# First attention of an eight-stage kernel: a new order by half block, layer norms on GpSimd, the softmax division moved into the rows of the result

### Which function is being tuned?

```python
def _layernorm(x, axis=-1, eps=1e-05):
    m = jnp.mean(x, axis=axis, keepdims=True)
    v = jnp.var(x, axis=axis, keepdims=True)
    return (x - m) / jnp.sqrt(v + eps)
...
    def _L0_attn_ref(x, wq, bq, wk, bk, wv, bv, wo, bo):
...
        scale = jnp.asarray(K_DIM ** 0.5, x.dtype)
        Q = x @ wq + bq
        K = x @ wk + bk
        V = x @ wv + bv
        scores = jnp.einsum('bqk,bsk->bqs', Q, K) / scale
...
        mask = col <= row + 1
        scores = jnp.where(mask, jnp.asarray(-1000000000.0, scores.dtype), scores)
        attn = jax.nn.softmax(scores, axis=-1)
        out = jnp.einsum('bqs,bsk->bqk', attn, V)
        return out @ wo + bo
...
    x = x + _layernorm(_L0_attn_ref(_layernorm(x, axis=-1), L0_attn_wq, ...), axis=-1)
    x = x + _layernorm(_L0_ffn_ref(_layernorm(x, axis=-1), ...), axis=-1)
    x = x + _layernorm(_L1_attn_ref(...)); x = x + _layernorm(_L1_ffn_ref(...))
    x = x + _layernorm(_L2_attn_ref(...)); x = x + _layernorm(_L2_ffn_ref(...))
    x = x + _layernorm(_L3_attn_ref(...)); x = x + _layernorm(_L3_ffn_ref(...))
    return x
```

### Which lines change?

PE no longer handles a whole block in phases. In one pass of the loop it transposes the probabilities of block n, half by half, and between them computes the scores of block n+1, the values of n+1, queries and keys of n+2 and the transposed x of n+2. The statistics of x are taken for block n+3, and GpSimd instead of VectorE does both normalisations (the lines of `pre_normalise` and `post_normalise`, now called with the GpSimd engine). The probabilities go undivided into the products; the reciprocal of the row sums multiplies the result's rows, in the four instructions that also add the output bias. The semaphore of the three projections is split in three. The mathematics are the same.

```diff
@@ -764,86 +764,106 @@
...
-        nmax, total, inv = sb("neg_max", [128, 2, 2]), sb("total", [128, 2, 2]), sb("inv_total", [128, 2, 2])
+        nmax, total, inv = sb("neg_max", [128, 2, 2]), sb("total", [128, 2, 2, 2]), sb("inv_total", [128, 2, 2, 2])
...
+                def queries_keys(n):
                     pe.wait_ge(xnT_done, n + 1)
                     wait(pe, q_done, n)
-                    pe.matmul(A[:, :], w["L0a_wq"][:, :], xnT[:, s, :], start=True, stop=True).then_inc(proj_full, 1)
+                    pe.matmul(A[:, :], w["L0a_wq"][:, :], xnT[:, n % 2, :], start=True, stop=True).then_inc(q_full, 1)
                     wait(pe, k_done, n)
-                    pe.matmul(B[:, :], w["L0a_wk"][:, :], xnT[:, s, :], start=True, stop=True).then_inc(proj_full, 1)
+                    pe.matmul(B[:, :], w["L0a_wk"][:, :], xnT[:, n % 2, :], start=True, stop=True).then_inc(k_full, 1)
+
+                def values(n):
+                    pe.wait_ge(xnT_done, n + 1)
                     wait(pe, v_done, n)
                     for t in range(tiles):
...
+                def scores_of(n, b):
+                    pe.wait_ge(q_done, n + 1)
+                    pe.wait_ge(k_done, n + 1)
+                    wait(pe, pT_done, 2 * n + b - 1)
+                    for h in range(2):
+                        at = b * SEQ + h * 128
+                        ins = pe.matmul(by_half(S[b])[:, h, :], qT[:, n % 2, at:at + 128],
+                                        kT[:, n % 2, b * SEQ:b * SEQ + SEQ], start=True, stop=True)
+                    ins.then_inc(s_full, 1)
+
+                def prob_transpose(n, b):
+                    pe.wait_ge(exp_done, 2 * n + b + 1)
+                    for k in range(2):
+                        for h in range(2):
+                            ins = pe.transpose(S[b][:, k * SEQ + h * 128:k * SEQ + h * 128 + 128],
+                                               prob[:, b, h, k * 128:k * 128 + 128], core.ident[:, :])
+                    ins.then_inc(pt_full, 1)
+
+                def outputs(n, b):
+                    pe.wait_ge(pT_done, 2 * n + b + 1)
+                    if b == 0:
+                        pe.wait_ge(v_done, n + 1)
+                        wait(pe, oT_done, n)
+                    for k in range(2):
+                        ins = pe.matmul(by_half(O)[:, b, :], v[:, n % 2, 2 * b + k, :], probT[:, b, k, :],
+                                        start=k == 0, stop=k == 1)
+                    ins.then_inc(o_full, 1)
 
...
                 def body(n, s, first, last):
-                    pe.wait_ge(q_done, n + 1)
-                    pe.wait_ge(k_done, n + 1)
-                    for b in range(2):
-                        if not first:
-                            pe.wait_ge(pT_done, 2 * n + b - 1)
-                        for h in range(2):
-                            at = b * SEQ + h * 128
-                            ins = pe.matmul(by_half(S[b])[:, h, :], qT[:, s, at:at + 128],
-                                            kT[:, s, b * SEQ:b * SEQ + SEQ], start=True, stop=True)
-                        ins.then_inc(s_full, 1)
+                    prob_transpose(n, 0)
                     if not first:
                         result(n - 1)
-                    pre_transpose(n + 1, 1 - s)
                     if not last:
-                        project(n + 1, 1 - s)
-                    pe.wait_ge(v_done, n + 1)
-                    for b in range(2):
-                        pe.wait_ge(p_done, 2 * n + b + 1)
-                        for k in range(2):
-                            for h in range(2):
-                                ins = pe.transpose(S[b][:, k * SEQ + h * 128:k * SEQ + h * 128 + 128],
-                                                   prob[:, b, h, k * 128:k * 128 + 128], core.ident[:, :])
-                        ins.then_inc(pt_full, 1)
-                    for b in range(2):
-                        pe.wait_ge(pT_done, 2 * n + b + 1)
-                        if b == 0:
-                            wait(pe, oT_done, n)
-                        for k in range(2):
-                            ins = pe.matmul(by_half(O)[:, b, :], v[:, s, 2 * b + k, :], probT[:, b, k, :],
-                                            start=k == 0, stop=k == 1)
-                        ins.then_inc(o_full, 1)
-
-                pre_transpose(0, 0)
+                        pre_transpose(n + 2)
+                        values(n + 1)
+                    outputs(n, 0)
+                    if not last:
+                        scores_of(n + 1, 0)
+                    prob_transpose(n, 1)
+                    if n + 2 < count:
+                        queries_keys(n + 2)
+                    outputs(n, 1)
+                    if not last:
+                        scores_of(n + 1, 1)
+
+                pre_transpose(0)
                 for signal, c in core.loaded(name):
                     pe.wait_ge(signal, c)
-                project(0, 0)
+                queries_keys(0)
+                values(0)
+                pre_transpose(1)
+                for b in range(2):
+                    scores_of(0, b)
+                queries_keys(1)
                 blocks(pe, count, body)
                 result(count - 1)
...
-                def qk(n, s):
+                    if n >= 2:
+                        eng.wait_ge(k_full, n - 1)
+                        eng.wait_ge(v_full, n - 1)
+                    eng.activation(core.xnT[:, :] if n == count else xnT[:, n % 2, :], T[:, :], ACT.Copy)\
+                        .then_inc(xnT_done, 1)
+
+                def qk(n):
                     wait(eng, s_full, 2 * n - 2)
-                    eng.wait_ge(proj_full, 3 * n + 1)
-                    eng.activation(qT[:, s, :], A[:, :], ACT.Identity, bias=w["L0a_bq"][:, :]).then_inc(q_done, 1)
-                    eng.wait_ge(proj_full, 3 * n + 2)
-                    eng.activation(kT[:, s, :], B[:, :], ACT.Identity, bias=w["L0a_bk"][:, :]).then_inc(k_done, 1)
                 def exps(n, b):
                     eng.wait_ge(max_done, 2 * n + b + 1)
+                    wait(eng, pt_full, 2 * n + b - 1)
                     for h in range(2):
                         ins = eng.activation(prob[:, b, h, :], scores[:, b, h, :], ACT.Exp, bias=nmax[:, b, h:h + 1],
-                                             accum_out=total[:, b, h:h + 1])
+                                             accum_out=total[:, n % 2, b, h:h + 1])
                     ins.then_inc(exp_done, 1)
 
+                def copy_probT(n, b):
+                    eng.wait_ge(pt_full, 2 * n + b + 1)
+                    wait(eng, o_full, 2 * n + b - 1)
+                    eng.activation(probT[:, b, :, :], by_half(S[b]), ACT.Copy).then_inc(pT_done, 1)
+
                 def body(n, s, first, last):
-                    copy_xnT(n + 1, 1 - s)
-                    exps(n, 0)
-                    exps(n, 1)
+                    copy_probT(n, 0)
                     if not last:
-                        qk(n + 1, 1 - s)
-                    for b in range(2):
-                        eng.wait_ge(pt_full, 2 * n + b + 1)
-                        if not first:
-                            eng.wait_ge(o_full, 2 * n + b - 1)
-                        eng.activation(probT[:, b, :, :], by_half(S[b]), ACT.Copy).then_inc(pT_done, 1)
+                        copy_xnT(n + 2)
+                    copy_probT(n, 1)
+                    if not last:
+                        exps(n + 1, 0)
+                    if n + 2 < count:
+                        qk(n + 2)
                     eng.wait_ge(o_full, 2 * n + 2)
                     wait(eng, y_full, n)
                     eng.activation(oT[:, :, :], by_half(O), ACT.Copy).then_inc(oT_done, 1)
-
-                copy_xnT(0, 0)
+                    if not last:
+                        exps(n + 1, 1)
+
+                copy_xnT(0)
                 for signal, c in core.loaded(name):
                     eng.wait_ge(signal, c)
-                qk(0, 0)
+                qk(0)
+                copy_xnT(1)
+                exps(0, 0)
+                qk(1)
+                exps(0, 1)
                 blocks(eng, count, body)
 
             @block.vector
             def _(dve):
-                def copy_v(n, s):
-                    dve.wait_ge(proj_full, 3 * n + 3)
+                def statistics(n):
+                    wait(dve, norms.xn_done, n - 1)
+                    if n == count:
+                        dve.wait_ge(norms.yn_free, 3)
+                    norms.pre_statistics(dve, n, n % 2)
+
+                def copy_v(n):
+                    dve.wait_ge(v_full, n + 1)
                     wait(dve, o_full, 2 * n - 2)
                     bias = w["L0a_bv"][:, :].rearrange("p (o f) -> p o f", o=1).to_broadcast([128, tiles, D])
-                    dve.tensor_tensor(v[:, s, :, :], by_tile(V), bias, ALU.add).then_inc(v_done, 1)
```

(128 more changed lines are left out.)

### Where does the old version spend its time?

The page is one execution under the profiler, slowest core; times in us unless marked ns, Lnnn a source line. Parts: engine busy times, 40 slices in busy tenths (PEclk is TensorE's granted clock), DMA queues, the critical chain, the costliest instruction groups (busy, mean ns, idle before and its releaser), DMA issues. The chain is left out here.

```text
span 2350.6 us, 47803 instructions
## 1 busy us (share of the span) xinstructions
PE 2151.4 (92%) x18404; PEld 1291.1 (55%) x18404; DVE 1391.1 (59%) x3738; ACT 1094.6 (47%) x1779; POOL 707.6 (30%) x1411
## 2 busy tenths in 40 slices
PE   6786999999997999997899969999969999899998
PEld 4533777777775444443566644444436666444443
DVE  6964566666665555553788856777648888212111
ACT  3432455455553444442477753333316777433332
POOL 2233233333332001001567630010135775201000
PEclk9997999999998999998799989999978999999999
DMA  2001000000000000001433300000023333000000
GB/s 64 1 8 51 3 3 3 3 3 3 3 3 16 1 0 1 0 0 50 117 103 100 110 27 0 1 1 1 1 83 111 101 103 94 2 5 9 5 9 9
DMA packets 55765, 70.94 MB, mean 30 GB/s; under 512 B 8258, under 2 KB 43394, under 8 KB 55010
## 3 DMA queue, kind: packets, MB, share of 16 engines
q1 hardware_dynamic: 54708, 66.68, 9.7%
q0 software_dynamic: 832, 1.21, 0.2%
HBM read 52.88 MB, written 14.68 MB: 29 GB/s over the span
## 5 line engine op out<-in xcount | busy, mean ns | idle before, releaser
L1294 DVE TENSOR_REDUCE L3a_neg_max<-L3a_R 128x4 f32<-128x1024 f32 x128 | 154.7, 1220 | 32.1 <-PE L3a_R L1098 31.5
L1294 DVE TENSOR_REDUCE L2a_neg_max<-L2a_R 128x4 f32<-128x1024 f32 x128 | 154.7, 1220 | 31.6 <-PE L2a_R L1098 31.0
L379 PE MATMUL L1f_Y<-L1f_hidden,ffn_weights 128*128 128x512 f32 x320 | 162.8, 598 | 1.1 <-ACT L1f_cwT L599 1.1
L503 DVE TENSOR_TENSOR L1f_hidden<-L1f_C,L1f_activated 128x512 f32<-128x512 f32 x128 | 88.5, 692 | 119.4 <-ACT L1f_activated L445 118.5
L445 ACT ACTIVATE L2f_activated<-L2f_G,zero 128x512 f32<-128x512 f32 (+1 forms) x104 | 71.4, 687 | 188.1 <-PE L2f_C L370 172.6
L1185 ACT ACTIVATE L2a_expT<-L2a_R,zero 128x1024 f32<-128x1024 f32 x128 | 140.0, 1112 | 36.2 <-PE L2a_R L1110 36.2
L1185 ACT ACTIVATE L3a_expT<-L3a_R,zero 128x1024 f32<-128x1024 f32 x128 | 140.0, 1112 | 34.7 <-PE L3a_R L1110 34.5
L445 ACT ACTIVATE L1f_activated<-L1f_G,ffn_weights 128x512 f32<-128x512 f32 x128 | 88.0, 687 | 145.4 <-PE L1f_C L370 145.1
L495 DVE SCALAR_TENSOR_TENSOR L3f_hidden<-L3f_U,ffn_weights,L3f_activated 128x512 f32<-128x512 f32 x32 | 23.8, 746 | 214.6 <-ACT L3f_activated L445 214.4
L363 PE MATMUL L1f_G<-L1f_xnT,ffn_weights 128*128 128x512 f32 x280 | 143.1, 596 | 0.0
L1516 PE MATMUL L1a_G<-L1a_3R_R_and_4z_u,L1a_R_and_u 64*64 64x72 f32 x3072 | 123.1, 226 | 19.2 <-DVE L1a_3R_R_and_4z_u L1761 18.8
(11 more groups left out here) (483 smaller groups left out, 4880.9 us busy)
## 6 DMA issues: line engine op xcount, KB each, us to landing
L2a_q_stack<-L2a_scratch SPq DMA_DIRECT2D x32, 288.0 KB
L2a_k_stack<-L2a_scratch SPq DMA_DIRECT2D x96, 96.0 KB
L3a_q_stack<-L3a_scratch SPq DMA_DIRECT2D x32, 288.0 KB
L3a_k_stack<-L3a_scratch SPq DMA_DIRECT2D x96, 96.0 KB
L2a_scratch<-L2a_parts SPq DMA_DIRECT2D x32, 192.0 KB, 3.4
L3a_scratch<-L3a_parts SPq DMA_DIRECT2D x32, 192.0 KB, 3.3
ffn_weights<-in_L1f_w SPq DMA_DIRECT2D x2, 1024.0 KB, 6.7
ffn_weights<-in_L3f_h SPq DMA_DIRECT2D x2, 1024.0 KB, 7.2
```

Source lines behind the costliest of these rows:

```text
L379: ins = pe.matmul(Y[:, :], w, hid[0:items[k].rows, items[k].buffer, :], start=j == 0, stop=j == len(down) - 1 and not more)
L503: ins = dve.tensor_tensor(out, C[b][0:it.rows, :], a, ALU.mult)
L1294: dve.tensor_reduce(nmax[:, n % 2, c // 4, c % 2, at:at + 4], src, AX.X, ALU.max, negate=True)\
```

### What were the times without the change?

| what | value |
|---|---|
| time, median of 3 runs | 2353.12 us (2346.35 to 2354.05) |
| the profiled execution: its own time, its span | 2352.59 us, 2350.6 us |
| first scores multiply of blocks 4, 5 and 6 on VectorE (L911) starts at | 69.15, 81.72, 94.29 us |
| last step of the first attention (the last addition to x, L237) | 124.54 us, lasts 1.26 us |
| first product of the next stage (L363) starts at | 127.16 us |
| busy from 20 to 110 us, of 90 us: PE, DVE, ACT, POOL | 68.7, 83.7, 40.7, 23.3 us |
| scores of one half block on VectorE, three instructions in a row (L911, L913, L914) | 0.68, 0.69, 0.69 us |
| exponentials of one half block on ScalarE (L873), first start to last end | 71.31 to 72.41 us |
| whole span: PE, DVE, ACT, POOL busy | 92%, 59%, 47%, 30% |

### What did the forecast say?

VectorE, busy 9.35 of 10 us, was taken to bound the first attention, the only part changed. Seven steady blocks save 13 us, head and end cost 5 us: 8 us less, 2345 us, 8 times in 10 between 2336 and 2352 us.

### Faster or slower?

Change in run time: +0.21%.

The changed kernel takes 2354.86 us (median of 20 runs, 2351.97 to 2358.68), the kernel before 2348.32 us (20 runs, 2346.35 to 2354.37; the 2353.12 us ahead of the prediction were the median of the first three of them, and lie 4.8 us above the median of all). The ratio estimated from all these runs is 1.0021 with a 95% interval of 1.0014 to 1.0028: 0.21% slower, some 5 us (the two medians alone are 6.5 us apart). The profiled execution of the changed kernel took 2355.65 us, its span is 2353.8 us.

A forecast was written before the change was run, and what follows sets the result against it.

The forecast's parts named there:

- VectorE is the limit and will no longer be: First attention: VectorE, busy 9.35 of 10 us, falls from 11.7 to about 7.9 us of work a block.
- Three limits near 10.5 us: First attention's loop: GpSimd's work, PE's work and a circle of dependencies give a block of about 10.7 us, 1.9 us less.
- a circle from the scores through the exponentials back to PE: Loop: second half's scores, mask, maximum, exponentials, ScalarE's copy of probabilities, PE to the next second half; estimated at 10.5 us.
- Seven steady blocks, 13 us less: First attention's loop: 1.9 us less a block over seven steady blocks, 13 us less.
- The first pass and the longer finish behind the last block cost 5 us together: Head and end of the first attention: slower GpSimd normalisation, more work ahead of the loop and a longer finish cost 5 us.
- At the end, one normalisation that is 2.1 us longer: Behind the last block: the result's normalisation takes 2.1 us longer, counted within the 5 us.
- It would be slower if GpSimd and VectorE slowed each other, with GpSimd at 13 us a block: Rival, in the loop: mutual slowing puts GpSimd at 13 us a block, about 2361 us; slower overall had chance 0.05.
- the 8 us of gain that were forecast: Whole kernel: 13 us less in the steady blocks, 5 us more at head and end, 8 us less in sum.
- The forecast time: Whole kernel: 2345 us, 8 times in 10 between 2336 and 2352 us.

### Why was the prediction wrong?

The main cause of the measured outcome, 0.21% slower, is the place of one call. Ahead of its loop, VectorE takes the statistics of block 2 behind both halves of block 0's scores. It did so at 27.73 us before and does so at 27.86 us now, but PE's new order wants the normed x of block 2 in its first pass, ahead of the scores of block 1, where the old order wanted it behind them. GpSimd, which now normalises it, stood idle for 7.08 us until the statistics came, then needed 4.6 us; PE waited 6.15 us and went on at the lower of its two clocks, 1.2 instead of 2.4 GHz (granted clock 0.54 from 30 to 40 us). With this call alone moved ahead of the scores the kernel took 2346.91 us instead of 2354.86 us, by the ratios to the kernel before 0.34% or 8.0 us less, and was faster than before (0.9987, 0.9977 to 0.9996).

Point by point:

- *VectorE is the limit and will no longer be.* Right. A block took 12.57 us; with the normalisations and the division gone from VectorE, blocks follow at 10.27 us in the middle of the stage (VectorE's first scores of blocks 3, 4 and 5 start at 59.97, 70.24 and 80.51 us).
- *Three limits near 10.5 us (GpSimd's work, PE's work, and a circle from the scores through the exponentials back to PE), so a block of 10.7 us.* Near in size. The middle blocks take 10.27 us; PE has 8.53 us of work in 10 us there, so its work is not the limit, and whether the circle is, no run shows. Later blocks take 10.68 and 10.94 us (91.19 and 102.13 us), GpSimd's own limit: its normalisations of the result start 10.92 to 10.96 us apart from the second on. With the result's normalisation back on VectorE every block from the third on takes 10.27 us to the end.
- *Seven steady blocks, 13 us less.* Too many blocks. From the scores of block 1 to those of block 7 the kernel before took 73.2 us, the changed one 62.9 us: 10.4 us. The first of these six blocks was short before too, 10.38 us: VectorE's first list, that of block 0, had no result to finish, and its scores of blocks 0 and 1 start only 10.37 us apart (21.07 and 31.44 us).
- *The first pass and the longer finish behind the last block cost 5 us together.* This is the step that failed. The way to the scores of block 1 is 8.3 us longer (38.2 and 29.9 us), the way from the scores of block 7 to the end of the stage 3.7 us (26.4 and 22.7 us), 12.0 us by the traces of the two kernels. The forecast counted GpSimd's slower instructions in both places (3.12 instead of 1.11 us for the first block, and PE's first transpose did start 14.22 instead of 12.26 us into the span), but took the programs ahead of the loop as work to be added up. It didn't follow one block's x through them: load, statistics, normalisation, transpose, in the order in which each engine's list lets them come. So the wait of 6.15 us and the lower clock behind it have no term of their own in its 5 us.
- *At the end, one normalisation that is 2.1 us longer.* It comes more than once. One buffer for the result makes VectorE wait for GpSimd's normalisation of the block before, so the last three results come 7.2 us apart. With the result's normalisation back on VectorE alone, the kernel took 2351.09 us, 3.8 us less than the change, by intervals that just touch.
- *It would be slower if GpSimd and VectorE slowed each other, with GpSimd at 13 us a block.* They do slow each other, in places: VectorE's addition of the mask takes 0.89 to 1.15 us instead of 0.69 us in the later blocks. But GpSimd comes to 10.9 us a block, not 13, and six blocks still take 62.9 us, against 61.3 us with less work on GpSimd. So easing GpSimd wins 1.6 us in the loop, this slowing included, and that is not the outcome.

With the statistics moved ahead and the result's normalisation back on VectorE the kernel took 2342.72 us (0.9968 of before, 7.5 us by that ratio), near the 8 us of gain that were forecast: the gain was there, and the head and the end had eaten it. The forecast time itself was also reckoned from 2353.12 us, 4.8 us above the median of the 20 runs of the kernel before.

What stays open is the split of the 8.0 us between the wait and the lower clock behind it, which no run took apart. And the sizes agree only roughly: by the traces of the two kernels the stage is 1.7 us longer and the span 3.2 us, while the medians lie 6.5 us apart. The profiled execution of the kernel before was one of its slower ones (2352.59 us, median 2348.32 us); a single execution of each, with runs scattering over up to 8 us, can't resolve the rest.

### What carries over to other kernels?

When work moves to an engine that takes it up from another, follow the first blocks through every engine's program ahead of the loop, call by call: in the loop a list may run a block ahead, but the lead has to be built up first, and a call behind the wrong neighbour is paid for once by the whole chain. A call that was harmless in the old order can be late in the new one without having moved. Price the head, the steady blocks and the finish separately, and count how many blocks are really steady (six here, of eight, and one of them was cheap before). An engine with slower instructions and enough room in the loop still sets the pace at the end, where nothing overlaps its chain and a single buffer passes its latency on to each of the last blocks (7.2 us apart here).

### What did the runs show of the hardware?

VectorE and GpSimd held each other up in pairs that can be read off the changed kernel's timeline. L953 adds the mask to the scores, both operands in SBUF:

```profile
91.19 0.69 DVE L951 SCALAR_TENSOR_TENSOR L0a_scores<-L0a_S,attention_weights 128x512 f32<-128x512 f32 x1 [1.93 <-PE L0a_S L811]
91.25 1.27 POOL L237 TENSOR_TENSOR x_all<-x_all,L0a_y_normed 128x512 f32<-128x512 f32 x1
91.92 1.15 DVE L953 TENSOR_TENSOR L0a_scores<-L0a_scores,attention_weights 128x512 f32<-128x512 f32 x1
92.48 0.65 POOL L176 TENSOR_TENSOR L0a_pre_rstd<-L0a_pre_mean_var,eps 128x4 f32<-128x4 f32 x1
93.10 0.69 DVE L954 TENSOR_REDUCE L0a_neg_max<-L0a_scores 128x2 f32<-128x512 f32 x1
```

L951, with its scores from PSUM, keeps its 0.69 us beside GpSimd's addition. L953 begins during that addition and takes 1.15 us; GpSimd's tiny next instruction begins during L953 and takes 0.65 us, where it takes 0.20 us alone. The Trainium skill, "SBUF — State Buffer", section "Who interferes with whom", says that a VectorE instruction with two SBUF inputs contends with a GpSimd instruction that reads SBUF, over a pair of ports that is an exclusive lock, so that the order of issue decides which of the two is blocked. The trace agrees: VectorE's instruction grows from 0.69 to 1.15 us behind GpSimd's addition, and GpSimd's from 0.20 to 0.65 us behind VectorE's.

The kernel before had such a pair too, which the longer mean of VectorE's normalisation of x hinted at (496 ns, 337 ns for that of the result):

```profile
54.54 1.27 POOL L237 TENSOR_TENSOR x_all<-x_all,L0a_y_normed 128x512 f32<-128x512 f32 x1
...
54.61 2.05 DVE L188 TENSOR_SCALAR L0a_x_normed<-x_all,L0a_pre_mean_var,L0a_pre_rstd 128x128 f32<-128x128 f32 x4 [0.41 <-POOL L0a_pre_rstd L179]
```

These four normalisations took 2.05 us beside GpSimd's addition, and 1.11 us at 11.09 us, where GpSimd had none.

The 32 normalisations of the result, 128x128 each, take 25.0/32 us = 781 ns a tile on GpSimd, and took 8.8/32 us = 275 ns a tile on VectorE before the change. The Trainium skill, "GPSIMD Engine Reference", section "Engine selection", calls GpSimd's elementwise instructions with one input roughly line-rate. The trace doesn't bear that out for this instruction at this size: 781 ns are 2.8 times VectorE's 275 ns.

PE's clock: after 6.15 us of waiting its granted clock was at the lower level, 1.2 instead of 2.4 GHz (0.54 from 30 to 40 us), and products took nearly twice as long until about 39 us (the transposes at 39.59 us take 0.60 us again, those at 33.89 us took 1.11 us). Where the wait was taken away, the same products ran at the upper level, 1.06 instead of 1.91 us for the values.
